# One state-space convolution and a quantized feed-forward on eight cores: a six-step scan, low 16 bits transposed, and smoothings masked before they are spread

## The chip, the cores and the metric

The kernel runs on all 8 cores of one Trainium2 chip. The metric is the device time of the slowest core in microseconds. Each core has TensorE (PE), VectorE (DVE), ScalarE (ACT), GpSimd (POOL) and the queue engine SyncE (SP).

## The reference, cut to what matters

```python
# x: (32, 128, 2048) = (batch, channel, position); length: (32,)
K = 2.0 * jnp.einsum('hn,hnl->hl', Ct, jnp.exp(dtA[:, :, None] * jnp.arange(L))).real
y = causal_convolution(u=x, kernel=K) + x * D[:, None]      # written as an FFT
y = y * (jnp.arange(L)[None, :] < length[:, None])          # masked per batch row

x_flat = y.reshape(-1, 2048).astype(jnp.bfloat16)
xs = x_flat * inv_smooth                                     # once for gate, once for up
scale = max(max(abs(xs), axis=-1) / 127, 1e-8); q = round(xs / scale)
gate_out = (q_g @ w_gate.T) * scale_g * s_wgate ;  up_out = (q_u @ w_up.T) * scale_u * s_wup
inter = clip(silu(gate_out) * up_out, -10, 10).astype(jnp.bfloat16)
qi, si = the same quantization of inter, with inv_inter
out = x + (qi @ w_down.T) * si * s_wdown
```

Quantized values are whole numbers up to 127. The hidden width is 1024.

## The kernel before

Each core has 16 channels, worked on as four groups (`GROUPS`) of four channels (`CPG`) with 32 batch rows, which make the 128 rows of one tile. Everything that an engine does stands in one hand-written order in its block, and semaphores tie the orders together.

*Start.* VectorE and GpSimd make powers of exp(dtA) (`zr`, `zi`, `NPOW` powers of two), the tables of a block of 256 positions, and their splits in a high and a low fp16 half (`high_c`, `low_c`). SyncE loads the parameters, the smoothing and scale rows (`rows_t`, 18 rows of 512), and slices `x_conv` of u. `spread(n)` is a matmul that copies one row to all 128 partitions; ScalarE evicts it (`spread` in its block). `keep_warm(n)` are matmuls whose result nobody reads. `wg`, `wu` and `wd` are weights of 4 MB each, loaded from GpSimd's queue; `wd`'s room is first used by the second group's tables, so its load waits for `conv_done`.

*Scan.* The convolution goes by blocks: `states` makes the state at the end of each of seven super-blocks (32 columns each), and `double` passes them on. Before, three doubling steps (distances 1, 2, 4 with `SPLITS`) use three powers of the block's rotation, made as diagonal tables by `rotation(g, j)`. After each step ScalarE (`high_states`) and VectorE (`low_states`) take the states off as fp16 halves. `within` is the part inside a block, `from_states` what comes of the states. ScalarE's `y_rows` evicts, `turn_y` transposes.

*Feed-forward.* `scaled` multiplies by the smoothing row (`inv_gu`, which `mask` has set to zero behind the length), `largest` and `scale` make the quantization scale, `rounded_gate` (VectorE) and `rounded_up` (GpSimd) multiply by its reciprocal and add 1.5 * 2^23, and ScalarE's `rounded` takes that constant off and writes bf16. `turn_q` transposes them (16 transposes of 128x128), `turned_q` evicts, `gate_up` makes two 512-column halves for gate and for up, 16 matmuls each. `gate`, `silu`, `up`, `inner`, `largest_inner` and `rounded_inner` make the quantized hidden row, `turn_inner` and `down` the output, `result` scales it and adds the residual. TensorE runs group i's convolution, then `down` of group i-2 and `gate_up` of group i-1. `within(i, 1)` waits for the second half of `up` of group i-2, whose PSUM it takes over.

Of the kernel before, what the change touches and what calls it, by code (L numbers as in the profile page):

```python
# [6 lines left out]
F32 = mybir.dt.float32  # L7
BF16 = mybir.dt.bfloat16
F16 = mybir.dt.float16
I32 = mybir.dt.int32  # L10
# [17 lines left out]
STATES = L // SUPER - 1  # L28
SCOLS = STATES * B
STEPS = 3  # L30

SPLITS = ((0, 6), (1, 5), (2, 4), (4, 7))
# [5 lines left out]
IN_STEPS = 11  # L38
PAD = P
KROW = PAD + SUPER  # L40
NPOW = 11
# [3 lines left out]
ROWS = 18  # L45
SPREAD_AT = (4, 2, 12)
# [10 lines left out]
def program(nc, x_tok, x_conv, lens, params, d_row, w_gate, s_gate, w_up, s_up, w_down, s_down, inv_gate, inv_up,  # L57
            inv_inter, out):
    ctx = ExitStack()
    with ctx:  # L60
# [33 lines left out]
        lam16 = sb("lam16", [P, 2, STEPS, H, 2], F16)  # L94
# [5 lines left out]
        lam0 = sb("lam0", [P, 2, 2, CPG, 2, MODES], F16)  # L100
# [8 lines left out]
        q_up = xs[:, 1, :].bitcast(BF16)[:, 0:L]  # L109
        q_of = (q_gate[:, :], q_up)  # L110
# [9 lines left out]

        def hidden(m):

            room = xs[:, 1 if m == GROUPS - 1 else 0, :]
            return (room[:, 0:INNER], room[:, INNER:L], room[:, INNER:INNER + INNER // 2].bitcast(BF16),
                    room[:, INNER + INNER // 2:L].bitcast(BF16))
# [8 lines left out]
        def early(n, dt):  # L134
# [6 lines left out]
        lam1 = early(2 * 2 * CPG * 2 * MODES, F16).rearrange("p (s v c f n) -> p s v c f n", s=2, v=2, c=CPG, f=2)  # L141
# [4 lines left out]
                  lam0[:, :, :, :, :, :].rearrange("p a b c d e -> p (a b c d e)").bitcast(F32))  # L146
# [5 lines left out]
        lam_of = [lam1 if g == 1 else lam0[:, :, :, :, :, :] for g in range(GROUPS)]  # L152
# [26 lines left out]
        def scratch(*shape):  # L179
# [5 lines left out]
            if len(shape) == 3:  # L185
# [20 lines left out]
        iota_t = xo[:, :, :].rearrange("p a b -> p (a b)").bitcast(I32)  # L206
        zero = tab_c0[0:H, 0, :, 0:PAD]
        rows_t = tab_t[:, :, :, :].rearrange("p a b c -> p (a b c)").bitcast(F32)[0:ROWS, 0:512]

        row_of = [inv_gu[:, g, 512 * n:512 * n + 512] for g in range(2) for n in range(4)]  # L210
        row_of += [row[:, 512 * n:512 * n + 512] for row in (sw_g, sw_u, inv_i) for n in range(2)]
        row_of += [sw_d[:, 512 * n:512 * n + 512] for n in range(4)]

# [18 lines left out]
                      mm_ps[:, :, :].rearrange("p a b -> p (a b)")) for n in range(2)]  # L232
        s_bf = s_flat.bitcast(BF16)
# [32 lines left out]
        rows_in = sem("rows_in")  # L266
        pick_set = sem("pick_set")
# [70 lines left out]
        q_ready = sem("q_ready")  # L338
# [23 lines left out]
        def _(sp):  # L362
# [13 lines left out]
            def residual(m, n):  # L376
# [3 lines left out]
                elif n == 0:  # L380

                    sp.wait_ge(masked, 4)
                elif n == 2:

                    sp.wait_ge(d_ready, GROUPS - 1)
# [1321 lines left out]
```

## Time and profile before

| | |
|---|---|
| median of 3 runs | 225.98 us (224.97 to 227.02) |
| the profiled execution | 225.21 us, span of its slowest core 222.9 us |
| spans of the eight cores | 217.7 to 222.9 us |
| busy on the slowest core, of its span | PE 86%, DVE 78%, ACT 45%, POOL 47% |
| moved by DMA on it | 27.56 MB |

The span runs from the first to the last instruction of a core. Busy shares are averages over stages with different limits, so each stage is read by what its engines waited for.

### The profile page before, as it was taken

Reading aid. Unit: us, or ns where it says so; the run is one execution under the profiler, and the core shown is the slowest. Engines: PE = TensorE matmul, PEld = TensorE weight load, DVE = VectorE, ACT = ScalarE, POOL = GpSimd, SP = SyncE. Lnnn points to the kernel's source line nnn. Section 1 sums busy time; section 2 is a strip of 40 time slices with the busy share of each in tenths; the row PEclk is TensorE's granted clock in tenths of the full one; section 3 lists DMA queues with packets and bytes.
Section 4 is the critical chain, followed back from the end, with each engine's and each line's share of the span. In section 5 each row is a group of like instructions: output and inputs, shape, how many; then the busy total and the mean of one; then the engine's idle time right before and its main releaser. Section 6 shows DMA issues by size and latency. Waiting matters only on the chain.

```text
span 222.9 us, 3226 instructions; the slowest of 8 cores (217.7 to 222.9 us)
## 1 busy us (share of the span) xinstructions
PE 191.1 (86%) x1191; PEld 108.8 (49%) x1191; DVE 173.2 (78%) x318; ACT 99.6 (45%) x145; POOL 105.7 (47%) x124
## 2 busy tenths in 40 slices
PE   0199999995865899999929599999999999999992
PEld 0043423544743778765507436565674454444451
DVE  6930999969899979999996469773839997818843
ACT  2036663236721477888615914538190039430300
POOL 8343876997894029992590361851000002000392
PEclk9999999999696999999988969999999999999998
DMA  3999995110289999999999862670000258000054
GB/s 32 149 234 177 203 162 96 44 50 4 43 142 167 249 180 148 208 151 130 186 204 204 168 186 97 141 234 4 3 0 0 97 146 325 1 3 0 0 219 157
DMA packets 16372, 27.56 MB, mean 124 GB/s; under 512 B 1620, under 2 KB 5972, under 8 KB 16102
## 3 DMA queue, kind: packets, MB, share of 16 engines
q0 software_dynamic: 5312, 12.58, 36.0%
q1 hardware_dynamic: 11046, 14.79, 23.6%
q8 instruction: 9, 0.15, 0.2%
q14 instruction: 5, 0.04, 0.1%
HBM read 35.73 MB, written 4.22 MB: 179 GB/s over the span
## 4 chain that ended last, share of the span: by engine, by line
PE 48%; DVE 26%; issue 8%; ACT 8%; POOL 3%; DMA 3%; SPq 1%; DVEq 0%; ACTq 0%; POOLq 0%
PE mm_ps L1534 6%; PE y_ps L1534 6%; PE tp_ps L1580 5%; PE mm_ps L1580 5%; PE s_ps L1580 5%; DVE amax L1191 4%; DVE xs L1184 3%; DMA tab_t<-s_down 3%; PE y_ps L1463 3%; PE s_ps L1566 3%; PE y_ps L1476 3%; ACT qT L746 3%; DVE wd L1172 2%; ACT y L728 2%; POOL u L497 2%
## 5 line engine op out<-in xcount | busy, mean ns | idle before, releaser
L1534 PE MATMUL y_ps<-wu,qT 128*128 128x512 bf16 x128 | 28.6, 379 | 0.0
L1534 PE MATMUL mm_ps<-wg,qT 128*128 128x512 bf16 x128 | 28.6, 379 | 0.0
L625 POOL TENSOR_SCALAR xs<-xs,rs 128x2048 f32<-128x2048 f32 x4 | 7.9, 1980 | 41.8 <-DVE rs L1200 41.8
L497 POOL TENSOR_TENSOR u<-x_stage,u 128x512 f16<-128x512 f32 x8 | 9.7, 1223 | 33.5 <-ACT u L687 33.5
L1184 DVE TENSOR_TENSOR xs<-tp_ps,inv_gu 128x1024 f32<-128x1024 bf16 x16 | 18.6, 1215 | 7.7 <-PE tp_ps L1493 7.7
L1580 PE MATMUL tp_ps<-tab_t,pick 18*128 18x512 f32 x12 | 11.1, 1077 | 10.3 <-DMA tab_t<-s_down 10.3
L1534 PEld LDWEIGHTS mm_ps<-wg,qT 128*128 128x128 bf16 x128 | 12.3, 98 | 13.9
L1534 PEld LDWEIGHTS y_ps<-wu,qT 128*128 128x128 bf16 x128 | 12.3, 98 | 13.7
L728 ACT ACTIVATE y<-y_ps 128x512 bf16<-128x512 f32 x16 | 9.5, 596 | 20.9 <-PE y_ps L1476 20.8
L1191 DVE TENSOR_REDUCE amax<-xs 128x1 f32<-128x2048 f32 x8 | 18.2, 2277 | 0.1
L611 POOL TENSOR_TENSOR lam<-i,lam 128x512 f16<-128x512 f16 x16 | 18.1, 1157 | 0.0
L678 POOL TENSOR_TENSOR inv_gu<-xo,inv_gu 128x512 f32<-128x512 f32 x4 | 5.0, 1267 | 24.4 <-DVE xo L1269 24.4
L1566 PE MATMUL mm_ps<-wd,tab_t 128*128 128x512 bf16 (+1 forms) x56 | 13.7, 400 | 2.7 <-DMA wd<-w_down 2.7
L1463 PE MATMUL y_ps<-u,tab_t 128*128 128x512 f16 x36 | 11.0, 420 | 5.1 <-DVE xs L1219 4.4
L1440 PE MATMUL s_ps<-xst,lam 128*128 128x192 f16 (+2 forms) x108 | 9.7, 247 | 6.3 <-DVE xst L1117 6.2
L741 ACT ACTIVATE q_gate<-xs 128x1024 bf16<-128x1024 f32 x8 | 8.0, 1049 | 12.2 <-DVE xs L1205 12.2
L720 ACT ACTIVATE xst<-s_ps,sign 128x768 f16<-128x768 f32 (+3 forms) x12 | 7.9, 658 | 11.6 <-PE s_ps L1440 7.7
L1440 PEld LDWEIGHTS s_ps<-xst,lam 128*128 128x128 f16 x108 | 8.3, 107 | 8.9 <-issue 4.8
L746 ACT ACTIVATE qT<-tp_ps 128x1024 bf16<-128x1024 bf16 x12 | 11.6, 1021 | 1.3 <-PE tp_ps L1516 1.3
L1219 DVE SCALAR_TENSOR_TENSOR xs<-y_ps,sc,sw_u 128x512 f32<-128x512 f32 x8 | 6.0, 745 | 8.0 <-PE y_ps L1534 8.0
L687 ACT ACTIVATE u<-x_stage 128x512 f16<-128x512 f32 x8 | 4.8, 629 | 15.0 <-DMA x_stage<-x_conv 15.0
L1580 PEld LDWEIGHTS tp_ps<-tab_t,pick 18*128 18x128 f32 x12 | 3.6, 321 | 15.3 <-issue 14.0
(261 smaller groups left out, 449.0 us busy)
## 6 DMA issues: line engine op xcount, KB each, us to landing
wg<-w_gate POOLq DMA_DIRECT2D x4, 1024.0 KB, 17.6
wu<-w_up POOLq DMA_DIRECT2D x4, 1024.0 KB, 26.8
wd<-w_down POOLq DMA_DIRECT2D x4, 1024.0 KB, 25.8
x_stage<-x_conv SPq DMA_DIRECT2D x10, 256.0 KB, 11.7
inv_gu<-x_tok SPq DMA_DIRECT2D x2, 1024.0 KB, 7.3
out<-inv_gu SPq DMA_DIRECT2D x7, 256.0 KB, 2.5
qT<-x_conv SPq DMA_DIRECT2D x6, 256.0 KB, 13.6
tab_t<-kpad SPq DMA_DIRECT2D x3, 512.0 KB, 6.1
```

The source lines that it names most:

```text
L497: pool.tensor_tensor(out=u_of[g][:, c, 1, :], in0=x_slots[slot_of(n)], in1=u_of[g][:, c, 0, :], op=ALU.subtract).then_inc(u_lo, 1)
L611: pool.tensor_tensor(out=lam_of[g][:, j % 2, v, :, :, :].rearrange("p c f n -> p (c f) n"), in0=i64[:, :].unsqueeze(1).to_broadcast([P, 2 ...
L728: act.activation(y[:, :, c, :], y_ps[:, c % 2, :].rearrange("p (i b) -> p i b", b=B), ACT.Copy, scale=1.0 / KSCALE).then_inc(y_ready, 1)
L741: act.activation(q_of[g][:, part], xs[:, g, part], ACT.Copy, bias=-ROUND).then_inc(q_ready, 1)
L746: act.activation(qT[:, n // 2, 8 * (n % 2):8 * (n % 2) + 8, :].rearrange("p k t -> p (k t)"), qT_ps[i][n], ACT.Copy).then_inc(qT_sb, 1)
L1184: last = dve.tensor_tensor(out=xs[:, g, part], in0=tp_ps[:, half, :], in1=inv_gu[:, g, part], op=ALU.mult)
L1191: dve.tensor_reduce(amax[:, g:g + 1], xs[:, g, :], axis=AX.X, op=ALU.max, apply_absolute_value=True).then_inc(amax_ready, 1)
L1440: last = pe.matmul(s_of[g][:, c, B * d:SCOLS], lam_of[g][:, n % 2, w, c, :, :].rearrange("p f n -> p (f n)"), xst_of[g][:, v, c, 0:SCOLS - ...
L1463: pe.matmul(y_ps[:, s, :], tab_t_g[:, c, w, 0:P], u[:, c, v, :], start=(w == 0 and v == 0), stop=False, skip_group_check=True)
L1534: last = pe.matmul(gu_ps[n], qT[:, g, k, :], w[:, k, 512 * half:512 * half + 512], start=(k == 0), stop=(k == NB - 1))
L1566: last = pe.matmul(dn_ps[m][n][:, 0:width], qiT_of[m % 2][:, k, :], wd[:, k, first:first + width], start=(k == 0), stop=(k == KIN - 1))
L1580: pe.matmul(spread_ps[n % len(spread_ps)], pick[:, n:n + 1].to_broadcast([ROWS, P]), rows_t, start=True, stop=True).then_inc(spread_done, 1)
```

## The change

- **Scan.** `STEPS` is 6: instead of three doublings, each step passes one super-block's state (32 columns) to the next. One power is enough, so `NPOW` is 9, and `rotation(g)` makes one table for each group. High and low halves are taken off one state at a time, seven per group. In groups 2 and 3 a step stands after the first eight matmuls of each `gate_up`, and two more between them.
- **Loads.** u's first slices are issued ahead of the rows. The smoothings of gate and up leave `rows_t` (10 rows are left) and come as quarters, each broadcast to the 32 batch rows. w_up's first two loads are issued near the start, right after w_gate's.
- **Masks.** VectorE masks these quarters (two steps of 512 columns in the power chain, in place of four of 1024 in the scan), and eight spread matmuls with `pick_b` copy the masked rows to all channels; six of all spreads stand in the scan, and the 12 first ones ahead of it.
- **Rounding.** What is transposed is the low 16 bits of value + 1.5 * 2^23, read at every second bf16 place (`q_of`, `qi_room`), and the evictions read them as int16. ScalarE's `rounded` is gone. `rounded_gate` and `rounded_inner` move from VectorE to ScalarE, but for the last group's `rounded_inner`.
- **Hidden row.** GpSimd multiplies silu by the up scale row (`weighted`), and `up` multiplies its PSUM by that in one pass and writes bf16. The separate product of silu and up is gone.

```diff
-SPLITS = ((0, 6), (1, 5), (2, 4), (4, 7))
+STEPS = STATES - 1
-            for src, n in ((inv_gate, 4), (inv_up, 4), (s_gate, 2), (s_up, 2), (inv_inter, 2), (s_down, 4)):
+            for c in range(CPG):
+                load_x(0, c)
+            for src, n in ((s_gate, 2), (s_up, 2), (inv_inter, 2), (s_down, 4)):
...
+            for g, src in enumerate((inv_gate, inv_up)):
+                for n in range(4):
+                    sp.dma_start(inv_rows[B * n:B * n + B, g, :],
+                                 src[QUARTER * n:QUARTER * n + QUARTER].partition_broadcast(B)).then_inc(inv_in, 16)
...
             load_w(0, 12)
+            load_w(1, 0)
+            load_w(1, 4)
...
+            def weighted(m, n):
+                part = slice(512 * n, 512 * n + 512)
+                gate = hidden(m)[0][:, part]
+                pool.wait_ge(silu_done, 2 * m + n + 1)
+                pool.tensor_tensor(out=gate, in0=gate, in1=sw_u[:, part], op=ALU.mult).then_inc(weighed, 1)
...
+            def rounded_gate(i):
+                act.wait_ge(rs_ready, 2 * i + 1)
+                act.activation(xs[:, 0, :], xs[:, 0, :], ACT.Copy, scale=rs[:, 0:1], bias=ROUND).then_inc(t_ready[0], 1)
...
             act.wait_ge(id_step, 4)
-            spread(SPREAD_AT[0])
...
+            dve.wait_ge(iota_set, 1)
+            dve.wait_ge(inv_in, 16 * 8)
+            dve.wait_ge(ends_ready, 5)
+            dve.scalar_tensor_tensor(out=inv_rows[:, 0, :], in0=iota_t, scalar=ends[:, 0:1], in1=inv_rows[:, 0, :],
+                                     op0=ALU.is_lt, op1=ALU.mult).then_inc(masked, 1)
...
+                dve.wait_ge(weighed, 2 * m + n + 1)
+                dve.scalar_tensor_tensor(out=hb[:, part], in0=gu_ps[2 + n], scalar=sc[:, m % 2, 1:2],
+                                         in1=hg[:, part], op0=ALU.mult, op1=ALU.mult).then_inc(u_scaled, 1)
...
                 for c in range(CPG):
                     for w, v in PARTS:
-                        last = pe.matmul(s_of[g][:, c, B * d:SCOLS],
-                                         lam_of[g][:, n % 2, w, c, :, :].rearrange("p f n -> p (f n)"),
-                                         xst_of[g][:, v, c, 0:SCOLS - B * d], start=False, stop=(w == 1),
+                        last = pe.matmul(s_of[g][:, c, B * n + B:B * n + 2 * B],
+                                         lam_of[g][:, w, c, :, :].rearrange("p f n -> p (f n)"),
+                                         xst_of[g][:, v, c, B * n:B * n + B], start=False, stop=(w == 1),
...
             turn_b(0)
             states(0)
+            spread(12, 13)
             double(0, 0)
             turn_b(1)
             double(0, 1)
+            spread(13, 14)
+            double(0, 2)
             states(1)
+            double(0, 3)
+            spread(14, 15)
+            double(0, 4)
+            double(1, 0)
+            double(0, 5)
+            spread(15, 16)
+            double(1, 1)
             within(0, 0)
-            double(0, 2)
+            double(1, 2)
+            spread(16, SPREADS)
             within(0, 1)
-            double(1, 0)
             from_states(0, 0)
+            double(1, 3)
             from_states(0, 1)
+            double(1, 4)
             convolve(0, 2)
-            double(1, 1)
+            double(1, 5)
             convolve(0, 3)
-            double(1, 2)
             turn_y(0)
```

## Rows read from the trace of the kernel before

**Rows 1.** Two of the eight cores: span and mean granted clock of TensorE.
```profile
core 0: 218.0 us, clock 0.969
core 7: 222.9 us, clock 0.966
```

**Rows 2.** The chain of waits, core 7: start us, us, engine, tile, line.
```profile
3.07 7.13 DMA tab_t<-s_down
...
10.33 3.75 PE tp_ps L1580 x4
```

**Rows 3.** TensorE's timeline, core 7: start, us, line, instructions, idle before.
```profile
48.49 2.15 PE L1408 MATMUL mm_ps<-ident,tab_c 128*128 128x128 f16 x16
...
56.58 1.15 PE L1440 MATMUL s_ps<-xst,lam 128*128 128x192 f16 x12 [3.33 <-DVE xst L1117]
...
80.39 1.07 PE L1493 MATMUL tp_ps<-ident,y 128*128 128x128 bf16 x16 [0.18 <-ACT y L728]
...
110.89 0.81 PE L1463 MATMUL y_ps<-u,tab_t 128*128 128x512 f16 x3
...
116.48 1.44 PE L1463 MATMUL y_ps<-u,tab_t 128*128 128x512 f16 x3 [4.45 <-DVE xs L1219]
...
124.76 1.07 PE L1493 MATMUL tp_ps<-ident,y 128*128 128x128 bf16 x16
128.51 1.87 PE L1566 MATMUL mm_ps<-wd,tab_t 128*128 128x512 bf16 x6 [2.68 <-DMA wd<-w_down]
```

**Rows 4.** ScalarE's timeline, core 7.
```profile
20.62 0.63 ACT L687 ACTIVATE u<-qT 128x512 f16<-128x512 f32 x1 [1.91 <-DMA qT<-x_conv]
```

**Rows 5.** VectorE's timeline, core 7.
```profile
21.93 0.34 DVE L974 TENSOR_TENSOR xs<-xs 128x176 f32<-128x176 f32 x1 [8.96 <-ACT xs L788]
...
46.78 2.77 DVE L1111 TENSOR_TENSOR tab_c<-wd,tab_c 128x512 f16<-128x512 f32 x2 [2.32 <-ACT tab_c L694]
...
53.12 1.79 DVE L1145 TENSOR_TENSOR wd<-wd 128x768 f32<-128x768 f32 x1
...
62.49 5.00 DVE L1172 TENSOR_TENSOR lam<-i,lam 128x512 f16<-128x512 f16 x2
...
110.82 2.02 DVE L1231 TENSOR_SCALAR xs<-xs 128x512 bf16<-128x512 f32 x1
112.87 2.28 DVE L1233 TENSOR_TENSOR xs<-xs,inv_i 128x512 f32<-128x512 bf16 x1
...
115.59 0.73 DVE L1219 SCALAR_TENSOR_TENSOR xs<-y_ps,sc,sw_u 128x512 f32<-128x512 f32 x1
...
117.94 0.43 DVE L1231 TENSOR_SCALAR xs<-xs 128x512 bf16<-128x512 f32 x1
```

**Rows 6.** GpSimd's timeline, core 7: the second of the last table's three operations.
```profile
112.51 2.08 POOL L591 TENSOR_TENSOR lam<-z_all,es 128x1024 f32<-128x1024 f32 x1
```

**Rows 7.** Windows, core 7: busy PE, PEld, DVE, ACT, POOL; PEclk, DMA share, GB/s.
```profile
60.00:92.00 32.00, 26.22 (x257) 21.25 (x256) 30.47 (x27) 16.02 (x25) 19.37 (x15) 0.93 1.01 180
92.00:128.50 36.50, 29.20 (x232) 18.03 (x229) 31.40 (x37) 24.04 (x31) 21.03 (x15) 0.95 0.99 175
```

**Rows 8.** Groups by form, core 7: count, busy us, mean ns, idle before.
```profile
L720 ACT ACTIVATE xst<-s_ps,sign 128x256 f16<-128x256 f32 x3 | 1.4, 463 | 0.6 <-PE s_ps L1440 0.6
L741 ACT ACTIVATE q_gate<-xs 128x1024 bf16<-128x1024 f32 x8 | 8.0, 1049 | 12.2 <-DVE xs L1205 12.2
...
L1117 DVE SCALAR_TENSOR_TENSOR xst<-s_ps,sign,xst 128x256 f16<-128x256 f32 x3 | 1.4, 475 | 1.1 <-ACT xst L720 1.1
L1205 DVE TENSOR_SCALAR xs<-xs,rs 128x2048 f32<-128x2048 f32 x4 | 6.3, 1564 | 0.1
...
L1440 PE MATMUL s_ps<-xst,lam 128*128 128x96 f16 x36 | 2.5, 230 | 2.9 <-DVE xst L1117 2.9
L1516 PE MATMUL tp_ps<-ident,q_gate 128*128 128x128 bf16 x48 | 3.2, 219 | 0.0
...
L678 POOL TENSOR_TENSOR inv_gu<-xo,inv_gu 128x512 f32<-128x512 f32 x4 | 5.0, 1267 | 24.4 <-DVE xo L1269 24.4
```

More of the change, by code:

```diff
@@ L524, in _ @@
             load_w(0, 12)
+            load_w(1, 0)
+            load_w(1, 4)
+            for k in range(4):
+                pool.affine_select(out=pick_b[:, k, :, :], in_=pick_b[:, k, :, :], compare_op=ALU.not_equal, fill=1.0,
+                                   base=-B * k, pattern=[[0, CPG], [-1, B]], channel_multiplier=1).then_inc(pick_ready, 1)
             pool.wait_ge(zis_ready, 1)
@@ L637, in _ @@
                                op=ALU.add).then_inc(d1_ready, 1)
-            rotation(0, 0)
-            rotation(0, 1)
+            rotation(0)
             for c in range(CPG):
                 low_part(1, c)
-            for k in range(0, NB, 4):
-                load_w(1, k)
+            load_w(1, 8)
+            load_w(1, 12)
             make_d(2)
@@ L656, in _ @@
             rounded_up(0)
-            rotation(2, 1)
             load_wd(4)
             load_wd(6)
-            rotation(2, 2)
+            weighted(0, 0)
+            weighted(0, 1)
             rounded_up(1)
@@ L667, in _ @@
             low_part(3, 3)
-            rotation(3, 0)
-            rotation(3, 1)
+            rotation(3)
             rounded_up(2)
-            rotation(3, 2)
+            weighted(1, 0)
+            weighted(1, 1)
             rounded_up(3)
+            weighted(2, 0)
+            weighted(2, 1)
+            weighted(3, 0)
+            weighted(3, 1)
             for k, (m, n) in enumerate(POOL_SUMS):
@@ L910, in _ @@
             dve.memset(sign[HALF:P, :], -1.0)
+            for n in range(4):
+                dve.memset(ends[B * n:B * n + B, 1:2], -float(QUARTER * n)).then_inc(ends_ready, 1)
             for f in range(2):
@@ L1067, in _ @@
             grown = mark(next(grow))
+            dve.scalar_tensor_tensor(out=inv_rows[:, 1, :], in0=iota_t, scalar=ends[:, 0:1], in1=inv_rows[:, 1, :],
+                                     op0=ALU.is_lt, op1=ALU.mult).then_inc(masked, 1)
             dve.wait_ge(m_root, 2)
@@ L1365, in _ @@
             m = GROUPS - 1
-            rounded_inner(m - 1)
+            scale_inner(m - 1)
             gate(m, 0)
@@ L1535, in gate_up @@
                                      w[:, k, 512 * half:512 * half + 512], start=(k == 0), stop=(k == NB - 1))
+                    if step is not None and k == NB // 2 - 1:
+                        double(m + 2, step)
                 last.then_inc(gu_done, 1)
             def turn_inner(m):
-                pe.wait_ge(qi_ready, m + 1)
+                pe.wait_ge(ti_ready, m + 1)
+                if m == TAIL:
+                    pe.wait_ge(qT_sb, 4 * GROUPS)
+                if m > TAIL:
+                    pe.wait_ge(qiT_sb, 2 * m)
                 for k in range(KIN):
                     half, at = k // (KIN // 2), P * (k % (KIN // 2))
-                    last = pe.transpose(qiT_ps[m][half][:, at:at + P], hidden(m)[3][:, P * k:P * k + P], ident[:, :])
+                    last = pe.transpose(qiT_ps[m][half][:, at:at + P], hidden(m)[2][:, P * k:P * k + P], ident[:, :])
                     if k % (KIN // 2) == KIN // 2 - 1:
@@ L1597, in _ @@
             last.then_inc(k_done, 1)
-            spread(16, ROWS)
             keep_warm(7)
@@ L1651, in _ @@
                 for n in range(4):
-                    gate_up(i - 1, n)
-                    if more and n < STEPS:
-                        double(i + 1, n)
+                    gate_up(i - 1, n, (0, 1, 3, 5)[n] if more else None)
+                    if more and n in (1, 2):
+                        double(i + 1, 2 * n)
                     if n == 1:
```

329 lines of the change are left out of this document (165 added, 164 removed).

## The prediction, made before the changed kernel was built

> **What bounds the kernel now.** Read first the spans of the cores: the time is that of the slowest, core 7 with 222.9 us, and an even core is done 4.9 us earlier [rows 1]. The profiled execution took 225.21 us, 2.3 us more than core 7's span and 0.8 us less than the median of 225.98. I work out a difference in core 7's span and take it from the median.
>
> Then follow the chain of waits and TensorE's timeline on core 7. There are four stretches.
> - *Before the scan, to 50.6.* TensorE begins its spreads when the last row lands at 10.2, and one spread is two matmuls, so 1.7 us [rows 2]. Eighteen of them, the kernel product and 11 warming matmuls bring it to 48.5 [rows 3]. Beside it VectorE waits until 21.9 for the two sines, which stand on ScalarE behind the fourth slice of u, in at 20.6 [rows 4], and until 46.8 for ScalarE's halves of the first table, queued behind the last spread evictions [rows 5].
> - *Scan, to turn_y(0) at 80.4* [rows 3]. VectorE is free for the first states only at 54.9 [rows 5]; two of its rotation products then take 5.0 us beside GpSimd [rows 5], and the masks follow.
> - *To the first down product.* TensorE has work without a gap from turn_y(0) to 110.9, then about 4.5 us of idle until VectorE's second up half, then about 2.7 us for w_down, which ends at 128.5 [rows 3]. VectorE is late because the steps of its inner product stretch while GpSimd makes the last table: the clamp from 0.43 to 2.02 us, the product after it to 2.28 [rows 5, 6]. The DMA engines are full from 60 to 128.5 [rows 7].
> - *After 128.5* TensorE is nearly always busy, and VectorE and ScalarE fit beside it.
>
> **The change, part by part.** Times are those of core 7.
> 1. *Order of the first loads.* The u slices are issued 6 small transfers sooner, some 2 us, and the powers are 9 instead of 11; sines come 0 to 2.5 us sooner, taken: 2. The rows now stand behind 1 MB of u in the same queue, so I put them at 18 to 21, taken 18.7 (the fourth slice's 20.6 less 2).
> 2. *Spreads.* Twelve instead of eighteen before the scan: 18.7 + 12 x 1.73 = 39.4, 0.9 for two warming matmuls, 1.8 for the kernel product, 3.2 for seven warming ones: 45.3. Before it was 48.5, so 3.2 sooner. ScalarE has no eviction left behind the first table, whose halves then wait for VectorE's and GpSimd's products alone, about 40.6; VectorE's rest of the first table ends near 44.5. turn_b(0) so ends near 46.3 against 50.6.
> 3. *Masks.* Two steps over 512 columns at most 0.75 each [rows 5] now stand in the power chain; 1.5 us against the 2 of part 1. They also wait for 512 KB of broadcast rows, which I put at 24 to 26, and VectorE comes at 26.2. Late rows would shift the scan one for one.
> 4. *Before the first state* VectorE still has the second group's products, 5.4 us [rows 5]: free at 49.9, first states at 51.0 instead of 56.4. This product, not TensorE, decides.
> 5. *Scan.* A step of ScalarE and one of VectorE over 128 columns cost 0.35 each (256 columns: 0.46 and 0.48, less the slope of the larger ones) [rows 8]. Twelve matmuls of 32 columns are bounded by 0.28 and 0.83, a third of and all of the 0.07 each that those of 96 columns keep TensorE busy (2.5 us for 36 [rows 8]); I take 0.5, nearer to the middle because the weight loads stay 128 wide. A step is 1.4 with its hops, six are 8.4, while three were 17. But TensorE's own order now holds six spreads (10.2 us) inside the scan and twelve steps of 0.5 against six that took 6.8. From turn_b(1) at 52.3, which waits for VectorE's low part of the table, its work to turn_y(0) adds up to 24.3: turn_b 1.0, eleven steps 6, five spreads 8.5, states 2.5, convolutions 6.3. That gives 76.6 without a wait. In order with ScalarE I find waits of 2.8 (the table's two evictions stand before high_states(0,3), the fourth spread before the second group's states), so 79.4 against 80.4. The four masks and two of VectorE's three late rotations are gone, which a VectorE that isn't last here doesn't turn into time. *Gain 1.0, between 0 and 3.8.*
> 6. *Rounding.* VectorE loses a rounding of 1.56 us a group, ScalarE four of 1.05 [rows 8] for one of about 1.9 (twice the columns, in one instruction). The product of silu and up and the scaling of up become one step of VectorE and one of GpSimd, at its 1.27 for two 512-column inputs [rows 8], between silu and up, where TensorE's up product takes 3.45 us, so it costs nothing; without that cover it would be 1.3 a half.
> 7. *To 110.9.* Three steps of group 2 took 2.3 us on TensorE, six take 3.1. Two of them, placed inside a product, wait about 0.55 each for VectorE's or ScalarE's states. So 30.5 + 0.8 + 1.1 after 79.4: 111.8. up(0,0) now stands behind the fifth state, which stands behind turned_q(1,0) on ScalarE: near 110 instead of 108.1. Then GpSimd's last table begins, 109.8 to about 117 in three operations, as before. VectorE's clamp and its product with inv_i each end at a boundary between two of these (before: 112.8 and 115.1 [rows 5], boundaries 112.5 and 114.6 [rows 6]). One blocked step less, but it starts one later: up(0,1) ends at 115.9 instead of 116.3, and within(2,1) starts near 116.0. The gap on TensorE shrinks from 4.5 to 3.2, perhaps without the fall of its clock to half that the 1.44 us for three 512-column matmuls show (0.8 in full) [rows 3]; worth 1.3 more, not counted.
> 8. *w_down.* Two of the four 1 MB loads of w_up leave the crowded stretch for one with idle DMA before 60. At the 180 GB/s of 60 to 92 that is 12 us off the queue [rows 7], and u and the tables of group 2 go ahead of w_down. w_down, asked for at 88, needed 36.7 us for 6.4 MB in all [rows 7]; with 1 to 2 MB of it gone earlier it lands at 119 to 124. The next wait is turn_inner and turn_y(2), which begins at 124.76 before [rows 3] and now at 124.4 (rounded_inner goes ahead of turned_q(1,1) on ScalarE, but its input is ready 1.3 us sooner). down(0,0) starts at 125.4 instead of 128.5. *Gain 3.1 with all before it.*
> 9. *After.* Six steps of group 3 instead of three: +0.8 on TensorE. turn_q(3,1) and turn_inner(3) wait for no ScalarE rounding: -0.35. The stride-2 transposes are taken at their price of today.
>
> Sum: -3.1 + 0.8 - 0.35 = -2.65 us; 225.98 - 2.65 = 223.3. Even cores never waited for w_down and come out near where they were, 218 to 219, so core 7 or its like stays the slowest.
>
> **GpSimd and VectorE.** The same clamp takes 2.02 and 0.43 us [rows 5], the long one ending as GpSimd's operation does [rows 6]. The Trainium skill, GPSIMD Engine Reference, section "Key points", says that GpSimd shares its SBUF interfaces with VectorE and contends with its 2-port modes and steps of two SBUF inputs, and that elementwise work is about twice as fast on VectorE. By that rule, the trace agrees, and eight moved products would each be a loss of 0.5 us (1.27 against 0.75). On the path it is not, since the weighted product is under TensorE's up product.
>
> **Rivals.**
> - *Nothing comes back* (0.25): the scan order and GpSimd's boundaries hold VectorE. If up(0,0) comes 0.5 us later than I have it, its second step misses a boundary and within(2,1) starts 2.3 us later; the wait for w_down then is only exchanged for one on VectorE: 223.3 + 2.3 = 225.6, up to 227. For it: three engines' orders are tied closer than before. Against: VectorE has about 5 us less to do between 81 and 116. That the early loads don't bring w_down sooner belongs here too.
> - *More than that* (0.15): TensorE's scan has no waits (2.8) and the clock stays at 2.4 GHz after the gap (1.3): 223.3 - 4.1 = 219.2.
> - *Slower: the transposes of the low halves* (0.12). They read 2-byte values at every fourth byte, 128 in turn_q and 32 in turn_inner, all but some on TensorE's path. No row has such a read; contiguous ones take 0.067 each (3.2 us for 48 [rows 8]). If each takes its double, 160 x 0.067 = 10.7 us: 234.0. It decides from 17 ns each, where the gain of 2.65 is gone. The spreads also read every four bytes, but at the fp32 rate [rows 2], and settle little. The Trainium skill, SBUF — State Buffer, section "Door 1: The DMA port swizzle", says that reads are at full rate while two hit the same 16 bytes, up to 8 bf16 elements of step; by it the transposes stay as they are and the sum stands.
> - *The rest* (0.03) is late rows for the masks (part 3), 2 to 4 us.
>
> **How the numbers follow.** The forecast of 223.3 has 0.45, with a range of its own of 221.3 to 225.0. A difference of 1%, 2.26 us, is what can just be told from none. Below 223.7 lie the better case and three quarters of the forecast's: 0.15 + 0.34, so 0.50. Within 1% lie the rest of it and the first rival: 0.37. Slower by over 1%: 0.13. For the range, 219.0 takes in the better case and 227.5 the first rival and late rows; the transposes stay out.
>
> **What will show it.** Right: spreads begin at 18 to 21; turn_b(0) ends near 46; six states come 1.4 to 3 us apart; turn_y(0) at 77 to 80; no wait for w_down on core 7; a gap before within(2,1) of about 3 us, ended by VectorE; 16 transposes of the low half in 1.1 us. Wrong, if the rows or u land much later than 20, if TensorE has a gap inside the scan longer than 2 us, if a wait in the inner product appears behind GpSimd's weighting, or if 16 transposes take over 1.3 us.

## The result, and the profile after

The changed kernel takes 218.89 us (median of four runs, 217.05 to 220.35) against 226.5 for the kernel before beside it: ratio 0.966, 95% interval 0.959 to 0.972, 7.6 us faster. The forecast was 2.65 us faster and 223.3; its range ended at 219.0. Medians here are of all executions, while ratios leave out those in which the cores of one die show a lower clock and take longer. The profiled execution took 219.75 us. Two of its cores and their clock, to hold against [rows 1]:

```profile
core 0: 218.2 us, clock 0.969
...
core 4: 207.6 us, clock 0.977
```

The cores were 5.2 us apart before (217.7 to 222.9) and are now 10.6 us apart. TensorE's timeline of the slowest, core 0 (start, us, line, instructions, idle before), for [rows 3]:

```profile
39.17 0.62 PE L1438 MATMUL mm_ps<-ident,tab_c 128*128 128x128 f16 x8 [2.75 <-DVE tab_c L1158]
...
46.50 0.45 PE L1469 MATMUL s_ps<-xst,lam 128*128 128x32 f16 x12 [0.58 <-DVE xst L1164]
...
72.06 1.07 PE L1522 MATMUL tp_ps<-ident,y 128*128 128x128 bf16 x16 [0.69 <-ACT y L755]
...
83.52 1.44 PE L1492 MATMUL y_ps<-wd,qT 128*128 128x512 f16 x3 [6.44 <-ACT y L755]
...
115.86 0.81 PE L1492 MATMUL y_ps<-u,tab_t 128*128 128x512 f16 x3 [1.05 <-DVE xs L1250]
...
124.75 1.07 PE L1522 MATMUL tp_ps<-ident,y 128*128 128x128 bf16 x16 [2.16 <-ACT y L755]
```

On core 4 the same rows read 71.21 for turn_y(0), no wait inside group 1, and 113.91 for turn_y(2). The wait of 6.44 us is new. ScalarE's timeline of core 0 says what it is; the first row is the sines, for [rows 4], and the last two, rounded_inner(0) and turned_q(1,1), stand before the wait of 2.16 us:

```profile
10.07 0.33 ACT L806 ACTIVATE xs<-xs 128x144 f32<-128x144 f32 x1 [1.36 <-DVE xs L999]
...
76.46 0.63 ACT L714 ACTIVATE u<-x_stage 128x512 f16<-128x512 f32 x1 [4.46 <-DMA x_stage<-x_conv]
79.36 0.63 ACT L714 ACTIVATE u<-x_stage 128x512 f16<-128x512 f32 x1 [2.28 <-DMA x_stage<-x_conv]
...
120.74 1.15 ACT L767 ACTIVATE q_gate<-q_gate,rs_i 128x1024 f32<-128x1024 f32 x1 [1.96 <-DVE rs_i L1282]
121.80 1.92 ACT L772 ACTIVATE qT<-tp_ps 128x1024 bf16<-128x1024 int16 x2
```

y_rows(1,0), for which TensorE waits, stands on ScalarE behind the conversion of group 2's u. The queues' rows of the same core (SPq is SyncE's queue, and GpSimd issues the weights) say why u is late: the small write of the kernel rows is issued at 46.18, their read only at 54.30, u from 55.37, and w_up's second half at 54.63:

```profile
46.18 1.04 SPq L432 DMA_DIRECT2D kpad<-q_gate  x2
54.30 0.40 SPq L384 DMA_DIRECT2D tab_t<-kpad  x1
54.74 0.58 SPq L384 DMA_DIRECT2D qT<-kpad  x1
55.37 2.46 SPq L380 DMA_DIRECT2D x_stage<-x_conv  x2
...
54.63 1.56 POOL L482 DMA_DIRECT2D wu<-w_up  x2
```

The other cores bear this out. The read is issued 7.1 to 8.5 us behind the write on all eight. On the five cores with a wait (0, 1, 2, 5, 7) w_up's second half is issued 0.14 to 1.10 us ahead of u; on the three without (3, 4, 6) it is issued 0.35 to 1.30 us behind u.

By stage, from one turn_y to the next (us; the last column ends at the span's end):

| kernel, core | turn_y(0) | to (1) | to (2) | to (3) | to the end |
|---|---|---|---|---|---|
| before, 7 | 80.39 | 11.19 | 33.18 | 41.31 | 56.8 |
| before, 0 | 79.07 | 11.20 | 33.52 | 36.79 | 57.4 |
| after, 0 | 72.06 | 21.71 | 30.98 | 36.19 | 57.3 |
| after, 4 | 71.21 | 11.72 | 30.98 | 36.20 | 57.5 |

The stage to (2) is 30.98 us on all eight cores, the stage to (1) 11.72 on three and 14.9 to 21.7 on five. turn_y(0) was at 78.6 to 82.6 before and is at 71.2 to 72.6 now, but for core 5 (76.06), which waits 3.36 us for its first table. So the early stretch won about 8 us, five cores gave back up to 10 of it before turn_y(1), and all won 2.2 us or more in the stage after it.

### The profile page after: what moved, and what is told of

It is laid out like the page before. It is cut to its first block, busy times and chain, and to the rows that moved or that the text cites. A ratio compares the mean times of both kernels' runs of the same rounds, so it can differ in the third digit from the quotient of the medians.

```text
span 218.2 us, 3509 instructions; the slowest of 8 cores (207.6 to 218.2 us)
## 1 busy us (share of the span) xinstructions
PE 178.0 (82%) x1319; PEld 103.1 (47%) x1333; DVE 142.7 (65%) x308; ACT 90.9 (42%) x144; POOL 103.7 (48%) x127
## 4 chain that ended last, share of the span: by engine, by line
PE 48%; DVE 25%; DMA 15%; ACT 5%; issue 4%; SPq 2%; ACTq 0%; DVEq 0%
PE mm_ps L1564 12%; DMA qT<-x_conv 11%; PE y_ps L1564 10%; PE y_ps L1604 5%; PE mm_ps L1604 5%; DMA kpad<-q_gate 4%; PE s_ps L1604 3%; DVE wd L1152 3%; PE y_ps L1492 2%; PE tp_ps L1546 2%; PE y_ps L1505 2%; DVE xs L938 2%; DVE q_gate L1263 2%; PE s_ps L1469 2%; DVE lam L1179 1%
## 5 line engine op out<-in xcount | busy, mean ns | idle before, releaser
L1214 DVE TENSOR_TENSOR xs<-tp_ps,inv_gu 128x1024 f32<-128x1024 bf16 x16 | 18.7, 1218 | 23.4 <-PE tp_ps L1522 23.4
L1564 PE MATMUL mm_ps<-wg,qT 128*128 128x512 bf16 x122 | 28.4, 379 | 0.3
L643 POOL TENSOR_TENSOR q_gate<-q_gate,sw_u 128x512 f32<-128x512 f32 x8 | 10.0, 1270 | 24.4 <-ACT q_gate L779 24.4
L513 POOL TENSOR_TENSOR u<-x_stage,u 128x512 f16<-128x512 f32 x8 | 9.5, 1196 | 24.3 <-ACT u L714 24.2
L1619 PE MATMUL tp_ps<-wd,pick 10*128 10x512 f32 x8 | 7.4, 1072 | 11.5 <-DMA wd<-s_down 11.5
L1164 DVE SCALAR_TENSOR_TENSOR xst<-s_ps,sign,xst 128x128 f16<-128x128 f32 x21 | 7.2, 344 | 14.2 <-ACT xst L747 14.2
L747 ACT ACTIVATE xst<-s_ps,sign 128x128 f16<-128x128 f32 x21 | 7.7, 366 | 15.7 <-PE s_ps L1469 11.0
L772 ACT ACTIVATE qT<-tp_ps 128x1024 bf16<-128x1024 int16 x12 | 11.6, 1017 | 4.5 <-PE tp_ps L1546 4.5
L761 ACT ACTIVATE xs<-xs,rs 128x2048 f32<-128x2048 f32 x4 | 8.0, 1994 | 9.8 <-DVE rs L1230 9.8
L1604 PE MATMUL mm_ps<-wd,tab_t 128*128 128x512 bf16 (+1 forms) x54 | 11.6, 363 | 0.1
L1250 DVE SCALAR_TENSOR_TENSOR xs<-y_ps,sc,q_gate 128x512 bf16<-128x512 f32 x8 | 6.0, 748 | 7.8 <-PE y_ps L1564 7.8
L1604 PE MATMUL y_ps<-wd,tab_t 128*128 128x512 bf16 x47 | 11.0, 379 | 0.1
L1469 PE MATMUL s_ps<-xst,lam 128*128 128x32 f16 x216 | 8.2, 176 | 2.5 <-DVE xst L1164 2.5
```

Source lines behind the costliest of these rows:

```text
L513: pool.tensor_tensor(out=u_of[g][:, c, 1, :], in0=x_slots[slot_of(n)], in1=u_of[g][:, c, 0, :], op=ALU.subtract).then_inc(u_lo, 1)
L643: pool.tensor_tensor(out=gate, in0=gate, in1=sw_u[:, part], op=ALU.mult).then_inc(weighed, 1)
L761: act.activation(xs[:, 0, :], xs[:, 0, :], ACT.Copy, scale=rs[:, 0:1], bias=ROUND).then_inc(t_ready[0], 1)
L772: act.activation(qT[:, n // 2, 8 * (n % 2):8 * (n % 2) + 8, :].rearrange("p k t -> p (k t)"), qT_ps[i][n].bitcast(I16), ACT.Copy).then_inc ...
L1214: last = dve.tensor_tensor(out=xs[:, g, part], in0=tp_ps[:, half, :], in1=inv_gu[:, g, part], op=ALU.mult)
L1469: last = pe.matmul(s_of[g][:, c, B * n + B:B * n + 2 * B], lam_of[g][:, w, c, :, :].rearrange("p f n -> p (f n)"), xst_of[g][:, v, c, B * ...
```

## The experiments

Ratios are to the kernel before run beside each, with 95% intervals. It took between 225.9 and 228.6 us, so times of different chips are compared by ratio.

**The order of the first loads undone.** 0.952 (0.945 to 0.959), 216.39 us.
```diff
-            for c in range(CPG):
-                load_x(0, c)
             ...   (the loads of rows_t)
+            for c in range(CPG):
+                load_x(0, c)
```


> The changed kernel with one thing undone: the first four slices of u are issued behind the rows of the scales again, as before. Theory A (the order of the first loads is the large missed term): the slices land near 13 to 20 instead of 5 to 11, VectorE has its sines near 20 instead of 10 to 11, turn_b(0) and with it turn_y(0) come 5 to 6 us later (turn_y(0) at 76.5 to 78), and the kernel takes 223.5 to 225 us. Rival, the forecast's sizing: the order is worth 2 us, so 221 us, and the rest of the early gain (turn_b(0) at 39.2) is from the fewer spreads. Third: the second half of the kernel is paced by transfers, and then less than 2 us of it reach the end.

turn_y(0) came at 74.0 to 77.8, 2 to 6 us later, where theory A had 76.5 to 78, and yet the kernel got faster: to (1) is 11.72 us on every core. The small write is issued at 49 to 52.5 here, and u goes out ahead of w_up's second half on every core. So the first slices' gain was more than eaten by the wait it made possible. All three numbers miss; the third reading is nearest.

**w_up late again.** 0.959 (0.950 to 0.968), 218.21 us.
```diff
-            load_w(1, 0)
-            load_w(1, 4)
...
-            load_w(1, 8)
-            load_w(1, 12)
+            for k in range(0, NB, 4):
+                load_w(1, k)
```


> The changed kernel with the four loads of w_up all at their old place, behind the second group's low parts on GpSimd. Theory A (the forecast's step 8): 2 MB more then stand in front of u of group 2 and of w_down, so the wait inside group 1 (6.4 us on core 0 now) grows by 4 to 8 us and w_down ends late again on the odd cores; 222 to 226 us. Rival: the two early loads only shift traffic, the x slices of group 2 are late for another reason, and the time stays within 1 us of 218.9.

Half of theory A held: w_down is waited for, 4.5 to 7.7 us on every core. The other half is reversed: no core waits for group 2's u. The queue on core 0:

```profile
45.93 0.67 SPq L432 DMA_DIRECT2D kpad<-q_gate  x2
47.80 0.40 SPq L384 DMA_DIRECT2D tab_t<-kpad  x1
```

The read is issued 1.9 us behind the write, not 8.1, and u is asked for at 48.9, ahead of w_up at 54.4. The early half of w_up takes away one wait and makes the other. The time is the rival's, but by chance, as one wait stands in for the other.

**u behind y, and the last table later.** 0.944 (0.935 to 0.953), 215.07 us, and 0.942 (0.930 to 0.953), 215.85 us.
```diff
-            high_part(2, 0)
-            high_part(2, 1)
-            high_part(2, 2)
             high_c(2)
             y_rows(1, 0)
             y_rows(1, 1)
-            high_part(2, 3)
+            high_part(2, 0)
+            high_part(2, 1)
...   (high_part(2, 2) and (2, 3) later; on GpSimd low_c(2) ahead of low_part(2, 0))
```


> The changed kernel with another order on ScalarE and GpSimd: group 1's evictions of y go ahead of the conversions of group 2's u, and the low part of the second table ahead of the low parts of u. Theory A (TensorE's wait of 6.4 us inside group 1 on core 0 is ScalarE standing in order behind a late transfer): the wait goes, convolve(1,3) ends near 80 on every core, what stays is a wait of 2 to 4 us before the second group's states on the slowest cores; 214 to 216 us, and cores 3, 4 and 6 stay within 0.5 us of 208 to 210. Rival: the states then wait for the same transfer for just as long, and the time is 218 to 219.

```diff
                     pool.wait_ge(s_done, CPG * g)
+                    pool.wait_ge(in_step, 6)
```


> The changed kernel with one added wait: GpSimd begins the last table only when VectorE has done the first group's two products with inv_i. Theory A (these products take 2.28 and 2.79 us because GpSimd's operations of two inputs run beside them): they take 0.75 each, rs_i(0) comes 3 to 3.5 us sooner, the idle of 2.16 us before turn_y(2) shrinks to under 0.7, that of 1.05 before within(2,1) to 0.5; the time falls by 1.5 to 2.5 us on every core. Rival: the two products are slow in themselves (their input is bf16, their output fp32), and nothing changes but the table, which comes 3 us later; 0 to +0.5 us.

Both theories held in their mechanism and not in every number. With y first the wait is gone on seven cores, at a price of 0.95 us (to (1) 12.66 and not 11.72 where nothing else is late). Core 6 waits for its tables, needs 15.54 us to (1) and ends at 212.6, where it was to stay near 208 to 210. With the table later, the product with inv_i takes 0.69 instead of 2.28 and 2.80 us, and to (2) is 27.97 instead of 30.98 on every core, 3.0 us where 1.5 to 2.5 were expected. VectorE after (core 4), then VectorE with the later table (core 0):

```profile
101.35 0.29 DVE L1259 TENSOR_SCALAR xs<-xs 128x512 bf16<-128x512 bf16 x1
101.68 2.28 DVE L1263 TENSOR_TENSOR q_gate<-xs,inv_i 128x512 f32<-128x512 bf16 x1
```
```profile
102.17 0.29 DVE L1260 TENSOR_SCALAR xs<-xs 128x512 bf16<-128x512 bf16 x1
102.50 0.69 DVE L1264 TENSOR_TENSOR q_gate<-xs,inv_i 128x512 f32<-128x512 bf16 x1
```

The same instruction on the same data differs by what GpSimd does beside it. The clamp takes 0.29 us in both, but it says nothing here: on core 4 it begins 0.05 us ahead of the table's first operation, at 101.40. Where a clamp does begin inside an operation of GpSimd, in group 2 after (core 0; GpSimd's row is two operations, to 181.55), it is held too, 0.50 against 0.28, and so on all eight cores:

```profile
181.20 0.50 DVE L1259 TENSOR_SCALAR xs<-xs 128x512 bf16<-128x512 bf16 x1
...
179.05 2.50 POOL L643 TENSOR_TENSOR q_gate<-q_gate,sw_u 128x512 f32<-128x512 f32 x2
```

**w_up's second half behind the table; all three.** 0.936 (0.929 to 0.943), 213.66 us, and 0.932 (0.924 to 0.940), 212.89 us.
```diff
-            load_w(1, 8)
-            load_w(1, 12)
             make_d(2)
+            load_w(1, 8)
+            load_w(1, 12)
```


> The changed kernel with the second two loads of w_up moved behind GpSimd's third table, some 6 us, so that group 2's four slices of u are issued ahead of them; everything else stays. Theory A (in the changed kernel the small write of the kernel rows to memory takes 7.8 us because the early half of w_up is still streaming, so that u of group 2 is asked for at 55.4 just behind 2 MB of w_up, which is what makes it late): the wait of 2.6 to 6.4 us inside group 1 falls below 1 us on every core, no wait for w_down comes instead, spans 207 to 211, 211 to 213 us in all. Rival: the slices are late because all cores draw on the same memory at that time, whatever is ahead of them in a queue; the waits stay between 2 and 6 us on four or five of the cores and the time at 217 to 219. Third: w_up or w_down is then late itself, and a wait of 3 us or more stands before the first up or down product.

> The changed kernel with three edits together: the second half of w_up behind the third table, group 1's evictions ahead of group 2's u on ScalarE, and the last table held until the two products with inv_i are done. By my theory they act at different places and add: spans of 204 to 207.5 on all cores, 207 to 210.5 us in all. Rival: what the first two win is the same wait, and the freed time shows up as a wait for w_down (it was 2.4 us on one core of the run with the later table alone); 211 to 214.

Theory A held for the first: to (1) is 11.72 on all cores, and the rival of a common memory limit is out. What stays are waits of 1.8 to 2.0 us for tables on three cores, since the read still comes 7.2 to 9.4 us behind the write; with them the time is 0.7 us above theory A's range. For the three together the rival held: they don't add. Core 3 waits 1.89 us for w_down, and its next 16 matmuls take 5.31 us where 15 take 3.40 on cores without a wait, so that to (3) is 39.85 and not 36.19. Core 7 waits 1.88 us for the same load and then needs 3.63 us for 16, so a wait of this length doesn't always cost the clock; what decides is open.

**Neither change of transfers.** 0.985 (0.978 to 0.992), 224.81 us. The edits are those of the first two experiments.

> The changed kernel with both changes of transfers undone: the scales' rows ahead of the first u slices, and all of w_up at its old place. What stays are the six-step scan, the late masks, the weighting on GpSimd, the rounding on ScalarE and the fewer passes. Theory A: turn_y(0) at 74 to 77 as with the order alone undone, and a wait for w_down of 2 to 5 us before the first down product, for 219 to 222 us; that is, most of the gain over the kernel before (5 to 7 us) is not from the transfers but from the scan, where a spread costs 0.9 us and not 1.7. Rival: it comes from the transfers, and without them the kernel takes 224 to 227 us.

turn_y(0) at 73.7 to 79.5, a wait for w_down of 2.5 to 7.9 us, and the rival's time. The scan, the masks, the weighting and the rounding alone are worth 1.5%. They bring turn_y(0) 2 to 5 us sooner than in the profile before, core by core, and turn_y(1) to turn_y(2) down to 30.98 here too, but w_down is not there sooner, and to (3) grows from 36.8 to 41.3 us before to 40.8 to 45.6. TensorE on core 3:

```profile
120.49 1.07 PE L1520 MATMUL tp_ps<-ident,y 128*128 128x128 bf16 x16 [2.15 <-ACT y L753]
129.46 1.89 PE L1602 MATMUL mm_ps<-wd,tab_t 128*128 128x512 bf16 x4 [7.90 <-DMA wd<-w_down]
```

**One edit each on the kernel before.** u first: 1.021 (1.013 to 1.028), 231.32 us. w_up early: 0.979 (0.972 to 0.987), 221.84 us. The edits are those of the change.

> The kernel before with one edit: its first four slices of u are issued ahead of the rows of the scales. Theory A (the order of the first loads is worth 3 to 6 us to the point where the scan starts only if nothing else holds it): the sines come at 10 instead of 22, but all eighteen spreads then stand behind rows that land near 11 to 12, TensorE reaches turn_b(0) about 1 us later than now, and what comes sooner is VectorE's table. turn_y(0) moves by -3 to +1 us. The wait for w_down, which is paced by transfers, takes back whatever is won: ratio to the kernel before between 0.985 and 1.00. Rival: the whole 6 us carry through to the end, 0.97.

> The kernel before with one edit: two of the four loads of w_up are issued some 40 us sooner, as in the changed kernel. Theory A (in the changed kernel the same edit took 8 us off a version with the old order of loads, by removing a wait for w_down of 2.5 to 8 us): the odd cores lose their wait for w_down of up to 4 us, the small write of the kernel rows takes 4 to 8 us instead of 2, and turn_y(0) does not move; ratio 0.975 to 0.985, that is 3.5 to 5.5 us. Rival: group 2's u or the tables get late in its place, ratio 0.99 to 1.00.

The second held, but for the small write: it is issued at 53 to 56 there, when the early loads are done, and the read follows in 2 us. For the first both readings fell: the order of the change makes the kernel before slower, with turn_y(0) at 83.5 to 85.8 and waits of 1.7 to 4.4 us for w_down on five cores. ScalarE and TensorE on core 1:

```profile
16.19 0.60 ACT L774 ACTIVATE inv_gu<-tp_ps 128x512 f32<-128x512 f32 x1 [8.84 <-PE tp_ps L1580]
...
22.84 0.34 ACT L786 ACTIVATE xs<-xs 128x176 f32<-128x176 f32 x1
```
```profile
14.12 3.74 PE L1580 MATMUL tp_ps<-tab_t,pick 18*128 18x512 f32 x4 [14.12 <-DMA tab_t<-s_down]
```

The rows now land at 14.1, TensorE starts its eighteen spreads 3.8 us later, and the sines are no sooner, as four spread evictions stand ahead of them on ScalarE. In the changed kernel the order pays, with those evictions moved behind the sines and with fewer spreads ahead of the scan; which of the two it needs was not tested.

**TensorE warmed ahead of the spreads.** One execution.
```diff
+            pe.wait_ge(id_ready, 1)
+            pe.wait_ge(u_hi, 1)
+            keep_warm(14)
             pe.wait_ge(rows_in, 16 * 4)
             spread(0, 12)
-            pe.wait_ge(id_ready, 1)
-            pe.wait_ge(u_hi, 1)
```


> The changed kernel with 14 matmuls of 512 columns ahead of the first spreads, while TensorE would wait for the rows. In the changed kernel a spread's matmul takes 0.85 us from 11.5 to 32 us and 0.43 between the scan's steps, with a granted clock of 1.00 shown for both. Theory A (the engine starts at half of its clock and gets the full one only after work of another sort or length): with the warming the first twelve spreads take 0.43 us a matmul and end 8 us sooner, and the end of the kernel does not move by more than 1 us, as VectorE's table is the last thing before turn_b(0). Rival: a spread with its weights from 10 partitions, or its rows in that part of SBUF, is slow in itself, and they stay at 0.85.

TensorE on core 0, with 14 matmuls ahead; then, in the changed kernel, its first spreads, the two and the seven warming ones behind them, and one inside the scan:

```profile
6.56 5.89 PE L1611 MATMUL y_ps<-u,ident 128*128 128x512 f16 x14 [6.56 <-ACT u L714]
12.38 1.98 PE L1619 MATMUL tp_ps<-wd,pick 10*128 10x512 f32 x4
14.20 2.33 PE L1619 MATMUL s_ps<-wd,pick 10*128 10x512 f32 x4
16.33 3.62 PE L1619 MATMUL mm_ps<-wd,pick 10*128 10x512 f32 x4
```
```profile
11.46 3.75 PE L1619 MATMUL tp_ps<-wd,pick 10*128 10x512 f32 x4 [11.46 <-DMA wd<-s_down]
...
32.37 1.06 PE L1611 MATMUL y_ps<-u,ident 128*128 128x512 f16 x2
...
34.74 1.68 PE L1611 MATMUL y_ps<-u,ident 128*128 128x512 f16 x7
...
44.88 1.04 PE L1625 MATMUL tp_ps<-xo,y 128*128 128x512 f32 x2
```

A spread's matmul does run at either rate, 0.46 and 0.85 us, but of the twenty-four only the first seven or so have the faster one (two rows of four in 1.98 and 2.33 us), and then it falls back though the engine is never idle: the spreads end 2 us sooner, not 8. The first theory is right on there being two rates and wrong on what brings them; why the rate falls under the fp32 spreads is open. The granted clock of this run follows the fall and reads 0.50 from 16 us on, at the same 0.85 us a matmul:

```profile
16.00:30.00 14.00, 14.00 (x17) 4.98 (x16) 13.65 (x68) 7.38 (x18) 10.88 (x30) 0.50 1.07 176
```

The end did move, to 229.8 us: two cores wait 15.6 and 16.2 us for the first table, where w_up had been issued ahead of the read of the kernel rows (55.38 against 56.15 on core 1). The two other cores with that order wait 6.0 and 6.2 us. Whether the warming has a part in that isn't shown.

**A version without waits.** 0.919 (0.913 to 0.925), 207.98 us; with one early load instead of two 0.926 (0.919 to 0.933), 209.80 us; the first again 0.923 (0.916 to 0.931), 208.13 us.
It has the later table and w_up's second half behind the third table, as above, and the first two loads of the residual held back:
```diff
             load_t(2)
+            load_x(3, 0)
+            load_x(3, 1)
+            sp.wait_ge(u_scaled, 1)
             residual(0, 0)
             residual(0, 1)
-            for c in range(CPG):
-                load_x(3, c)
+            load_x(3, 2)
+            load_x(3, 3)
```
The version with one early load has w_up's other three at the changed kernel's place.


> The changed kernel with the second half of w_up behind the third table, the last table held until the two products with inv_i are done, ScalarE's order as it is, and the first two residual loads (512 KB) held until about 104 us, so that w_down has the transfers to itself. Theory: turn_y(0) to turn_y(1) is 11.72 and not 12.67 us as with the other order on ScalarE, turn_y(1) to turn_y(2) 27.97, no wait for w_down above 0.5 us; spans 203.5 to 207.5, in all 207.5 to 210.5 us. Rival: the tables of the kernel rows, late by the 8 us of the small write on some cores, set the slowest core as in the two runs before (waits of 1.5 to 2.6 us), and the time stays at 211.5 to 213.

> As the run before, but with only one of w_up's four loads ahead of time and three of them at the place of the changed kernel's second half. Theory: the backlog of transfers ends near 46 us, so the small write of the kernel rows takes 2 to 5 us instead of 8, group 2's u is asked for near 50, ahead of the three loads, and no core waits for tables or for u; turn_y(0) at 71 to 72.5 on all cores, spans 203 to 206, 206 to 209 us in all. Rival: 1 MB later is 5.5 us more for w_down at 180 GB/s, and a wait of 2 to 5 us before the first down product makes it 211 to 213.

> The version without waits once more, beside the three above. Theory: 207.5 to 208.5 us, all spans within 2.5 us of each other. Rival: its narrow spread was chance, and one core or another waits for a table or w_down for 1 to 3 us, 209 to 211.

The first theory held: to (1) is 11.72 and to (2) 27.97 on every core. The spans lie between 204.0 and 206.0 us, 2.0 apart instead of 10.6. TensorE on core 1, one of the slower:

```profile
112.42 1.07 PE L1526 MATMUL tp_ps<-ident,y 128*128 128x128 bf16 x16 [0.24 <-ACT y L759]
113.99 3.63 PE L1608 MATMUL mm_ps<-wd,tab_t 128*128 128x512 bf16 x16 [0.50 <-DMA wd<-w_down]
```

With one early load the read follows the write in 1.9 to 2.2 us and no core waits for a table or for u, as its theory has it; w_down is up to 1.9 us late, as its rival has it, but smaller, and the time lies between the two. The repeat lies in its theory's range, but three cores wait 0.90 to 1.25 us for a table, so this can still happen.

**One thing undone in that version**, beside its 208.13. Weighting on VectorE: 210.01 us, 0.931 (0.925 to 0.937). Both roundings on VectorE: 210.85, 0.935 (0.929 to 0.941). Rows first: 213.0, 0.944 (0.938 to 0.950).

> The version without waits (second half of w_up behind the third table, last table held, first residuals held; 208.0 us) with one thing undone: the product of silu with the scales of up is made by VectorE ahead of each up half, not by GpSimd. Theory (the forecast's step 6 is right that the weighting costs nothing on GpSimd, and what it spares VectorE is worth something): 0.75 us more a half on an engine that ends the wait before within(2,1), so turn_y(1) to turn_y(2) grows from 27.97 by 0.5 to 1.5 us and turn_y(2) to turn_y(3) by 0 to 1; 208.5 to 210.5 us. Rival: VectorE has room while TensorE makes the up product, and silu is ready early, so nothing changes (within 0.3 us).

> The version without waits with the rounding of the gate rows and of the inner rows back on VectorE (one pass each, 1.56 and about 0.8 us), and none on ScalarE. Theory (the shorter stretch from turn_y(1) to turn_y(2) comes in good part from these passes gone from VectorE): that stretch grows from 27.97 by 1 to 3 us and turn_y(2) to turn_y(3) by 0.5 to 2, 210 to 213 us. Rival (the forecast's step 6, rounding free either way): within 0.5 us, or faster by some tenths since ScalarE's pass takes 1.99 and VectorE's 1.56 us.

> The version without waits with the rows of the scales ahead of the first u slices again. Theory A (the order is worth what VectorE's table comes sooner; the same edit moved turn_y(0) by 2 to 6 us in the changed kernel): turn_y(0) at 74 to 78, every stage after it of the same length, 211.5 to 213.5 us. Rival: waits for tables or w_down take it back here too, and the time moves by less than 1.5 us.

Every total is in its theory's range; two stages miss theirs (1.79 us for 0.5 to 1.5, and 0.93 for 1 to 3). Weighting on VectorE: to (2) 29.76 instead of 27.97, ended by VectorE; later stages the same. Rounding on VectorE: to (1) 11.19 (0.53 less, as its pass is the shorter one), to (2) 28.9, to (3) 38.0 or more; three cores also wait 1.3 to 1.9 us for w_down. Rows first: turn_y(0) at 75.9 to 78.1 instead of 71.3 to 72.5, all later stages the same: 4.9 us, the price of the order where nothing gives it back.

## Why the prediction was wrong

The direction was right, the size was not, and two misses hid each other. On the slowest core turn_y(2) was forecast at 124.4 and came at 124.75, near it by chance: turn_y(0) 7.3 us sooner than forecast, 10.0 us given back before turn_y(1), 2.3 us won after it. The last stretch, from there to the end, took 93.4 us, not 95.9. These stages give 2 of the 4.4 us by which the forecast was too high. The rest lies between that span and the median: 3.1 us before (225.98 against 222.9), which the forecast kept, and 0.7 now (218.89 against 218.2). The early waits fall on other cores from execution to execution: in the other three the slowest is core 6, 4 and 3, at 216.5, 215.5 and 218.8 us.

- *Step 1, the order of the loads: the term was mis-sized.* Worth 2 us in the sum; the powers begin at 14.3 instead of 21.9 [rows 5], and in the version without waits the order is worth 4.9 us to the end. I took the slices as 2 us sooner behind six small transfers. They are converted between 5.65 and 8.7 us, where the last was begun at 20.62 [rows 4], and the rows are in at 11.5 instead of my 18.7. So VectorE's chain and not a transfer comes to decide.
- *Steps 2 to 4.* turn_b(0) ends at 40.9 and not 46.3, since these steps stand on step 1. The kind was right: TensorE waits for VectorE's table (2.75 us), and the second group's product decides the first states. The masks cost 0.7 to 0.8 each and wait for no rows.
- *Step 5, the scan.* The spread's 1.7 us was read where TensorE ran at half its rate; inside the scan one takes about 0.9. Six are so 5.5 and not 10.2 us, and from the first state to turn_y(0) it is 26.0 instead of 28.4. The waits were counted too low: from turn_b(1), at 47.90, to turn_y(0) TensorE waits 5.5 us on core 0 and 4.5 on core 4, and not 2.8, 1.1 of it for GpSimd's low part of u and 1.0 for the second group's states. Its own work there is some 18.7 and not 24.3.
- *Step 6, free rounding and weighting.* The weighting costs nothing where it is now, as the step says; ScalarE's rounding costs 0.53 us before turn_y(1). That what they spare VectorE brings nothing is wrong: 1.9 and 2.7 us in the last comparison. Step 7 counted one blocked operation less, not the whole of it.
- *Step 7.* GpSimd's boundaries do hold VectorE, shown by the later table. The rule that step cited on GpSimd (the Trainium skill, GPSIMD Engine Reference, "Key points") names VectorE's 2-port modes and its steps of two SBUF inputs. The product is a step of the second kind, and the trace agrees. A clamp has one such input and is held too, 2.02 against 0.43 before and 0.50 against 0.28 in group 2; whether it runs in a 2-port mode no row shows. In group 0 the clamp now falls between two operations of GpSimd, where I had it blocked. So the gap before within(2,1) is 1.05 us and not 3.2, and TensorE keeps its clock behind it (0.81 for three matmuls). turn_y(0) to turn_y(2) is 42.7 instead of 45.0. The wait before turn_y(2), 2.16 us on all cores, I had not counted. The step names its cause, rounded_inner(0) ahead of turned_q(1,1) on ScalarE, but not that its scale waits for the second held product (from 116.75 for 2.79 us on core 0); ScalarE idles 1.96 us for it. On four cores the clock fell behind that wait, and to (3) is 37.78 us there instead of 36.19.
- *Step 8 is the one that failed in its mechanism.* No core waits for w_down, as it says (w_down was asked for from 91.8 us before, and not at 88). But "a stretch with idle DMA before 60" wasn't idle where it counts: the small write that gates the tables and group 2's u got stuck in it, and the second half of w_up then went ahead of u. I priced the load that moved and not the small one behind it. In the kernel before, the wait for w_down was also worth more than its 2.68 us: core 7 needed 37.6 us from its down product to turn_y(3), core 0 35.7, as its clock fell after the wait: 5.31 us for 16 matmuls, and 3.40 for 15 on core 0. That is 1.9 of the 2.4 us by which the last stretch is shorter. And the slowest core is one that never waited for w_down: core 0 is at 218.2 us, as the forecast has the even cores, but only because it won 7 us early and lost 10; cores 3, 4 and 6, which lost nothing, are at 207.6 to 209.8.
- *Step 9.* The 16 transposes of the low halves take 1.05 us as 16 contiguous ones do (1.07 for turn_y), and the rival of slower transposes is out. The rule cited there (the Trainium skill, SBUF — State Buffer, "Door 1: The DMA port swizzle") stood against that rival; by these 16, the trace agrees. The six steps instead of three cost nothing visible (to (3) 36.19 against 36.79).

Of the rivals, "more than that" came nearest, with 219.2, and for one of its two reasons: the clock does stay behind the gap before within(2,1), but the scan has more waits than forecast and not none.

## What to carry to other kernels

Price a large load that is moved by the small transfer that will stand behind it, and by who waits for that one; look for a write and read back through memory above all. A stage table from one marker to the next, for every core, separates a stage that got shorter everywhere from a wait that some cores have, and the slowest of eight takes the wait. Before taking a duration from a row, see whether the same instruction runs at another rate elsewhere in the trace.

## What the hardware showed that I had not expected

- The granted clock reads 1.00 from 15 to 30 us, and also from 30 to 34, while the matmuls up to 33.4 take twice the time of their like later: 0.85 against about 0.46 us for an fp32 spread, 0.53 (two in 1.06) against 0.24 (seven in 1.68) for a 512-column f16 one, which are the two levels 1.2 and 2.4 GHz. In the run with the warming the same spreads at the same 0.85 us read 0.50, so it is the 1.00 that misleads. The changed kernel's window of core 0:

```profile
15.00:30.00 15.00, 15.00 (x19) 5.67 (x18) 14.62 (x72) 7.59 (x17) 11.26 (x32) 1.00 1.06 188
```

- From the issue of a write of two times 8 KB to the issue of the read that waits for it went 1.9 to 2.2 us with the DMA engines near idle, and 7 to 9 us beside two early loads of weights (3.5 to 5.4 where it was issued 3 to 6 us later).
- GpSimd stretches VectorE's product of bf16 and fp32 from 0.69 to 2.28 us; it ends some 0.5 us behind GpSimd's own operation (103.96 and 103.41 on core 4). A clamp with one input is stretched too: 2.02 against 0.43 where it read fp32 [rows 5], and 0.50 against 0.28 from bf16 to bf16, begun 0.35 us ahead of that operation's end.
